# Pairwise bilinear interaction on eight cores: the w chunks read in pieces between the stores

## The edit

w gets a raw buffer for each of its eight chunks. Chunks 0 to 2 are read whole ahead of the stores. Each of chunks 3 to 7 is read in four pieces of 248 columns: piece t of chunk c+3 is issued in front of the store of step (c, t), with no wait of its own. ScalarE waits for all four pieces before it splits the chunk.

```diff
--- before.py
+++ after.py
@@ -44,7 +44,8 @@
     TURN_BANKS = 2
     SPLITS = 6
     XT_STEPS = 5
-    W_RAWS = 4
+    W_RAWS = CHUNKS
+    FIRST_LOADS = 3
     W_CHUNKS = 2
     STAGES = 12
     VECTOR_SPLITS = 2
@@ -186,22 +187,24 @@
                 sp.dma_start(x_sb[:, t].rearrange("b f d -> b (f d)"), x_v[t, :, :]).then_inc(x_loaded[t], 16)
 
             def load_w(c):
-                if c >= W_RAWS:
-
-                    wait_for_w_lo(sp, c - W_RAWS)
-                sp.dma_start(w_raw[c % W_RAWS][:, :], w[c, :, :]).then_inc(raw_loaded[c % W_RAWS], 16)
+                sp.dma_start(w_raw[c][:, :], w[c, :, :]).then_inc(raw_loaded[c], 16)
+
+            def load_w_piece(c, t):
+
+                lo, hi = W_COLS * t // TILES, W_COLS * (t + 1) // TILES
+                sp.dma_start(w_raw[c][:, lo:hi], w[c, :, lo:hi]).then_inc(raw_loaded[c], 16)
 
             for n in range(TILES):
                 if n < VECTOR_SPLITS:
                     load_w(n)
                 load_x(n)
-            for c in range(VECTOR_SPLITS, W_RAWS):
+            for c in range(VECTOR_SPLITS, FIRST_LOADS):
                 load_w(c)
 
             for s in range(STEPS):
                 c, t = divmod(s, TILES)
-                if t == 0 and c + W_RAWS < CHUNKS:
-                    load_w(c + W_RAWS)
+                if c + FIRST_LOADS < CHUNKS:
+                    load_w_piece(c + FIRST_LOADS, t)
 
                 sp.wait_ge(unit_done, units_through[s])
                 sp.dma_start(out_v[c, t, :, :], stage[:, s % STAGES, :]).then_inc(stored[s % STAGES], 16)
@@ -279,7 +282,7 @@
 
                 raw, high, low = w_halves(c, field)
                 if field == chunk_fields(c)[0]:
-                    act.wait_ge(raw_loaded[c % W_RAWS], 16 * (c // W_RAWS + 1))
+                    act.wait_ge(raw_loaded[c], 16 if c < FIRST_LOADS else 16 * TILES)
                     if c >= W_CHUNKS:
 
                         act.wait_ge(products_ready, units_through[TILES * (c - W_CHUNKS + 1) - 1])
```

## What the kernel has to compute

```python
def _L0_rec_ref(feature_emb, bilinear_W):      # (2048, 32, 64), (496, 64, 64)
    nf = feature_emb.shape[1]
    i_idx, j_idx = jnp.triu_indices(nf, k=1)
    v_i = feature_emb[:, i_idx, :]
    v_j = feature_emb[:, j_idx, :]
    proj = jnp.einsum('bpd,pde->bpe', v_i, bilinear_W)
    return proj * v_j                          # (2048, 496, 64)
```

## Where the time went without the edit

| | |
|---|---|
| time, median of 3 | 129.74 us (129.35 to 130.01) |
| span of the profiled execution, slowest core | 127.0 us (all cores 124.0 to 127.0) |
| busy: PE / VectorE / ScalarE / GpSimd | 68% / 66% / 67% / 43% |
| moved by DMA | 40.86 MB, mean 322 GB/s |
| HBM read / written | 8.26 MB / 32.51 MB |
| granted TensorE clock, mean, core 0 | 0.932 |

### Its profile

The page is one execution under the profiler, slowest core; times in us unless marked ns, Lnnn a source line. Parts: engine busy times, 40 slices in busy tenths (PEclk is TensorE's granted clock), DMA queues, the critical chain, the costliest instruction groups (busy, mean ns, idle before and its releaser), DMA issues.

```text
span 127.0 us, 1576 instructions; the slowest of 8 cores (124.0 to 127.0 us)
## 1 busy us (share of the span) xinstructions
PE 86.5 (68%) x492; PEld 75.1 (59%) x492; DVE 83.5 (66%) x131; ACT 84.6 (67%) x160; POOL 54.4 (43%) x62
## 2 busy tenths in 40 slices
PE   0002679888996899599769987994999689920000
PEld 0001368577995799499669966993899578600000
DVE  0070676777999499689946995997389949960000
ACT  4334843859999799989967997999579956000000
POOL 2002022550299649828972687487355730000000
PEclk9999999999999999999976999999599999998555
DMA  2999999999999999999999999999999999999940
GB/s 40 282 284 330 353 333 296 387 410 350 187 375 417 340 227 310 430 360 252 261 405 409 347 352 345 352 335 352 355 347 347 347 345 350 352 352 357 367 200 22
DMA packets 6344, 40.86 MB, mean 322 GB/s; under 512 B 704, under 2 KB 704, under 8 KB 5824
## 3 DMA queue, kind: packets, MB, share of 16 engines
q1 hardware_dynamic: 6336, 40.77, 95.2%
HBM read 8.26 MB, written 32.51 MB: 321 GB/s over the span
## 4 chain that ended last, share of the span: by engine, by line
PE 50%; ACT 14%; issue 9%; DMA 6%; DVE 5%; POOL 3%; DVEq 0%; SPq 0%; POOLq 0%; ACTq 0%
PE slot L332 40%; PE turn_bank L316 11%; DMA x_sb<-x 6%; DVE stage L374 5%; ACT xT L276 3%; ACT w_sb L286 3%; ACT xT L275 3%; ACT xT L273 2%; POOL x_parts L227 2%; ACT x_parts L263 2%; POOL w_sb L237 1%; DVEq L107 0%; SPq L192 0%; POOLq L236 0%; ACTq L270 0%
## 5 line engine op out<-in xcount | busy, mean ns | idle before, releaser
L374 DVE TENSOR_TENSOR stage<-slot,x_sb 128x928 f32<-128x928 f32 (+16 forms) x124 | 78.0, 684 | 18.0 <-PE slot L332 16.6
L332 PE MATMUL slot<-w_sb,xT 128*128 128x512 f32 (+9 forms) x368 | 78.2, 358 | 12.9 <-issue 6.4
L332 PEld LDWEIGHTS slot<-w_sb,xT 128*128 128x128 f32 x368 | 60.7, 201 | 21.0 <-issue 8.9
L237 POOL TENSOR_TENSOR w_sb<-w_raw,w_sb 64x864 fp32r<-64x864 f32 (+23 forms) x24 | 30.0, 1249 | 20.7 <-issue 14.7
L227 POOL TENSOR_TENSOR x_parts<-x_sb,x_parts 128x256 f32<-128x256 f32 x32 | 23.8, 748 | 26.9 <-ACT x_parts L263 25.4
L316 PE MATMUL turn_bank<-ident,x_parts 128*128 128x128 f32 x124 | 20.5, 291 | 12.5 <-POOL x_parts L227 12.4
L273 ACT CAST xT<-turn_bank 128x512 fp32r<-128x512 f32 (+1 forms) x32 | 18.2, 568 | 15.4 <-PE turn_bank L316 15.4
L316 PEld LDWEIGHTS turn_bank<-ident,x_parts 128*128 128x128 f32 x124 | 15.4, 149 | 15.3 <-issue 10.5
L286 ACT CAST w_sb<-w_raw 64x992 fp32r<-64x992 f32 (+30 forms) x31 | 19.0, 618 | 3.8 <-DMA w_raw<-w 3.1
L275 ACT CAST xT<-turn_bank 64x512 fp32r<-64x512 f32 (+1 forms) x32 | 18.3, 571 | 0.4
L276 ACT CAST xT<-turn_bank 64x512 fp32r<-64x512 f32 (+1 forms) x32 | 18.1, 565 | 0.4
## 6 DMA issues: line engine op xcount, KB each, us to landing
out<-stage SPq DMA_DIRECT2D x32, 992.0 KB, 13.4
x_sb<-x SPq DMA_DIRECT2D x4, 1024.0 KB, 13.1
w_raw<-w SPq DMA_DIRECT2D x8, 496.0 KB, 12.9
```

The source lines that it names most:

```text
L237: nc.gpsimd.tensor_tensor(low, raw, high.bitcast(fp32), ALU.subtract).then_inc(w_lo_by_pool, 1)
L332: done = nc.tensor.matmul(slot[number % SLOTS][:, m * BANK + lo:m * BANK + hi], stacked[:, h, r:r + ROWS], w_sb[c % W_CHUNKS][:, a + lo:a ...
L374: done = nc.vector.tensor_tensor(stage[:, s % STAGES, a:b].rearrange("b (p e) -> b p e", e=E), slot[number % SLOTS][:, m * BANK:m * BANK + ...
```

## On the chip

The changed kernel takes 132.07 us (131.94 to 132.64, median of 4) against 129.67 us (129.35 to 130.01, median of 4). That is 2.4 us slower by the medians. The profiled execution's slowest core, core 6, has a span of 129.9 us (before 127.0, core 0).

The account below looks back on a forecast made before the run. The prediction took the DMA queue as the bound: total bytes over the rate, plus time empty. Dry queue +1.5 us, small packets +0.9 us, spreading giving back 0.8 us: +1.6 us, 131.3 us, range 128.0 to 134.5.

Parts of the forecast that it names:

- the DMA sets the end, and compute doesn't: Whole kernel: 16 DMA engines full, data queue 95.2% of their span; compute ends before 113 us, stores run to 124.
- the queue runs dry behind the front, +1.5 us: Around the first stores: front loads end near 21.2 us, then the queue is empty for 1 to 2 us.
- One reason given: At the first stores: store and piece together take about 3.3 us, as much as the next store needs to arrive.
- the 1.8 us from a store's issue to moving data: First store, issued at 20.64 us: the queue needs roughly 1.8 us from issue to moving, estimated from the first slice.
- the small packets cost +0.9 us of an upper bound of 4.4 us: Pieces of w: 120 further packets per engine cost at most 4.4 us; most should overlap, leaving +0.9 us.
- a fixed 37 ns for a packet: Pieces of w: fixed cost of each packet, from 201 ns for 3968 bytes and 365 ns for 7936.
- spreading the reads gives back 0.8 us: Loads among stores: 332 GB/s against 348 for stores alone loses 1.9 us; spreading may return 0.8 us.
- The strongest other side: Mixed 40.5 us: small loads don't lower the rate, 372 GB/s saves 4.4 us, about 127 us; faster overall had 0.30.
- the later arrival of w would not hold up compute: Before each split: chunk c+3 is complete a whole chunk of steps early, so compute won't stall enough to empty the queue.

## Afterwards

### Why the prediction was right in direction and short in size

**The main cause.** The kernel is bound by its DMA queue, and the change, which moves no byte less, let the DMA engines run empty at the start and made the reads of w take them longer. The time rose from 129.67 to 132.07 us. w is read in eight chunks; the change leaves three of them in front of the first store and cuts the other five into pieces of 248 columns, one in front of each store. Two parts are shown by runs that undo or do one alone:

- The short front, about 1.0 us. With two of eight chunks of w no longer ahead of the first store, the front loads end as the first store arrives, and each store with its piece is done when the next one comes. With the eight pieces of those two chunks put back in front, the loss fell from 2.0 to 1.2%; with a short front and whole chunks behind it, no pieces at all, the kernel was 0.9% slower. Idle time of the engines between 18.5 and 40 us was none before, 1.10 us after and none when the front was filled.
- The packets of 992 bytes, 1.0 to 1.6 us. The same pieces in the order of the kernel before, with the front full, cost 0.8% (interval 0.56 to 1.05%), and one transfer for a chunk in packets of 992 bytes 1.3% (0.8 to 1.7%). A packet of 992 bytes takes 45 ns at the median, one of 3968 bytes 154 ns: four are 26 ns more than one, and at 40 rows for each engine that is 1.04 us.

Whether the spreading itself costs anything is not settled. With the front full, the pieces of the last three chunks spread over the stores gave 1.2%, and all pieces in the order of before 0.8%; the intervals overlap. The traces lean the same way, with the pieces of the five cut chunks taking each engine 8.78 us when they were spread, and 8.13 us when they came together. In the changed kernel they took 8.97 us, 2.15 us more than the whole chunks before; with 1.10 us of idle time that is more than the loss measured, so not all of either is lost time.

**Point by point.** The prediction was 131.3 us, 1.6 us slower than before; measured were 132.07 us, 2.4 us slower.

- That the DMA sets the end, and compute doesn't: right. The data queue took 95.2% of the span before and after, and the busy times of the compute engines did not change by more than a microsecond in any of the stretches from 24 to 110 us.
- That the queue runs dry behind the front, +1.5 us: right in kind, over in size; 1.0 us by time, 1.10 us by idle engines. At 21.5 us the engines of the slowest core moved 27 GB/s; before, over 300. One reason given holds: a store and a piece are 3.3 us of work, and the stores were issued 3.3 to 3.6 us apart. The other was mis-sized: the 1.8 us from a store's issue to moving data were taken from the kernel's very start, and in the changed kernel the first store's packets moved after 0.8 to 1.0 us.
- That the small packets cost +0.9 us of an upper bound of 4.4 us: right in kind, and near in size (1.0 to 1.6 us) by luck. The bound took a fixed 37 ns for a packet from the rates of two windows, one with reads of 3968 bytes and one with stores of 7936. By the medians of the same trace, 154 and 358 ns, two of the first take less than one of the second, so these two show no fixed cost. The medians of the packets of 992 bytes give 8.7 ns for each of 120 further ones on an engine. It was the bound that was too wide, and not an overlap that hid most of it. The Trainium skill, page DMA: Bandwidth & Descriptors, section Why small descriptors are slow (HBM only), states a fixed cost of about 3 cycles for a packet on beats of 32 bytes. An estimate by that page of the Trainium skill is 4 x (31 + 3) = 136 beats and cycles against 124 + 3 = 127, 7% more for the four; the trace agrees in kind and shows more, 180 against 154 ns, 17%. The Trainium skill, page DMA: Bandwidth & Descriptors, section Specifications, puts full rate at 512 bytes and up; the packets of 992 bytes here are past that and still cost 17%, and the measurement decides.
- That spreading the reads gives back 0.8 us: this step failed. The swings of the rate between 187 and 430 GB/s did vanish, and the rate settled at 309 to 343 GB/s, not above it; over 24 to 64.5 us it went from 332 to 324. That stretch also holds the idle time and the small packets. But with the same packets and a full front, spread pieces took 131.60 us and pieces that came together 131.30 us, at 338 to 342 and 336 to 343 GB/s on the eight cores from 24 to 80 us. The swings were no loss to be had back: before, the dips were followed by stretches of 372 and more, which the steady order doesn't reach. Without this term the sum would have been +2.4 us, which is what the medians show. That too would have been partly luck, with the term of the dry queue over and the rest under.
- The strongest other side, small reads that let the stores run at 372 GB/s throughout and give 127 us, fell with it: the changed kernel moved 325 GB/s between 64.5 and 80 us.
- That the later arrival of w would not hold up compute: right; ScalarE's only wait for w is the 3.0 us of the first chunk, as before (3.1).

**What stays open.** Pieces of 32 whole rows, with packets of 3968 bytes, were 1.5 to 2.0% slower too, with the front full or not, and wherever the rows lay. Their packets took 176 to 207 ns at the median instead of 154. Why a short transfer of whole rows slows its packets isn't known. So small packets are what cutting by columns costs, but it is not shown that a cut in another direction would be free.

### What to carry to other kernels

When one queue of transfers is full from the start to the end, moving a load later saves nothing, and it can cost up to the time in which the queue then stands empty (1.10 us idle cost about 1.0 us here, and 1.84 us cost 1.2 us): compare the end of the front loads with the first store's issue, and the gap between stores with the work in the queue for each. Cutting a load into narrower columns multiplies its packets; price them by the time of packets of that size and direction in a trace, times packets per engine, and not by the rates of windows with other work in them. An uneven rate is no loss as long as the engines stay busy: judge it by the mean over a whole period of dip and peak.

### What the runs showed of the hardware that was not expected

- With whole chunks among the stores, the rate goes up to 423 to 476 GB/s for some microseconds (24 to 28 us in the kernel before) and then down to about 200, with the engines full all the time; with stores alone it is a steady 347 to 349 over stretches of 16 us. 423 GB/s is one store packet of 7936 bytes in 300 ns on each of the 16 engines, and 298 ns is the least that such a packet took; over all stores the median is 358 ns. The Trainium skill, page DMA: Bandwidth & Descriptors, section Where 436 GB/s comes from, has 435 GB/s for the fabric and about 358 for a core's share of HBM. The plateau of 423 and the steady 347 lie just under these two; the cause of the dips is not shown by a run.
- Of the packets of 992 bytes after 26 us, those spread over the stores took 56 to 57 ns on average, and those that came together 50 to 51 ns, at the same median of 45: the slow quarter grows (75th of 100 at 55 to 58 and 45 to 46 ns).
- In the kernel before, the whole loads among the stores ran near the least time of their packets (154 ns at the median, 152 the least, 166 on average after 26 us; the two chunks ahead of the stores 178 on average), so a read of a whole chunk next to stores took its engines no longer than one at the front.
